# Attention with an int8 feed-forward layer: group 1's scores stacked, other banks at the start, new placement tables

## Chip, cores and metric

One core of one Trainium2 chip. Times are device microseconds of one execution; the result compares medians of runs taken on the same chip. An engine's busy time and its waits come from the trace of one profiled execution.

## What is computed

Eight sequences of 512 tokens with 512 features go through attention with 16 query heads, 4 key/value heads of 32 features each, a residual with layer norm, a feed-forward product in int8 (x and the weight are rounded per token and per output), and a second residual with layer norm:

```python
q = (x @ Wq).reshape(B, S, HQ, HEAD_DIM).transpose(0, 2, 1, 3)
scores = jnp.einsum('bhqd,bhkd->bhqk', q, k) / jnp.sqrt(jnp.asarray(HEAD_DIM, dtype=x.dtype))
attn = jax.nn.softmax(scores, axis=-1)
out = jnp.einsum('bhqk,bhkd->bhqd', attn, v)
x = _layernorm(x + _L0_attn_ref(x, L0_attn_Wq, L0_attn_Wk, L0_attn_Wv, L0_attn_Wo), axis=-1)
x_q = jnp.clip(jnp.round(x / x_scale), QMIN, QMAX).astype(jnp.int8)
acc = jnp.einsum('bnd,od->bno', x_q.astype(jnp.int32), w_q.astype(jnp.int32))
x = _layernorm(x + _L0_ffn_ref(x, L0_ffn_weight, L0_ffn_bias), axis=-1)
```

## The kernel before

**Batches, groups, units.** A batch is one sequence. Its 16 heads are four groups (i = 0 to 3), each of four heads (j), one per key/value head. A group has four steps (kt), one per 128 keys, and a step has four units, one per head: 64 units (u) make a batch's segment. In each unit, `scores_t` makes the transposed scores of one head (512 queries by 128 keys) in `st_bank`, ScalarE takes their exp into `probs`, and per step `pv` multiplies four heads by v into `o_bank`. GpSimd adds the exps of a group's four steps into `prob_sum` (`add_probs`, twelve additions a group), and `sums` reduces them on PE to the softmax's divisors in `z_bank`.

**Maxima ahead.** The row maxima have to be known before. 24 units ahead of its use, `scores` makes the same scores untransposed, from the stacked pieces in `q_stack` and `k_stack` (96 rows: high and low parts of three products), alternating between two banks of `s_bank`; VectorE takes one maximum over 512 columns per unit (`row_maxima`). A group's 16 maxima are turned on PE (`max_t`), split in two parts by ScalarE and VectorE (`max_hi`, `max_lo`), and sent by SyncE into two more rows of `q_stack` (`stack_max`).

**Precision.** Products are made of high and low parts: x, the weights, q, k and the attention output o each have a ScalarE copy (high) and a VectorE subtraction (low), so a projection is twelve products. Queries and keys then go through SyncE or GpSimd transfers, twelve per projection, into the stacks (`stack_heads`, L357).

**The start.** Batch 0 has nothing ahead of it. Its first 16 pairs of score tiles (`first_scores`, groups 0 and 1; a pair is two heads and 128 queries) are made directly from the unstacked parts, six products of 32 rows each, with one maximum over 1024 columns (`first_maxima`). Eight pairs come before the first segment, eight in its units 0 to 7. In the segment the FFN weight is prepared too: a maximum on VectorE, rounding on ScalarE, a turn on PE (`weight_transpose`), by the tables WEIGHT_DVE, WEIGHT_ROUND_ACT and WEIGHT_T_PE.

**What sets the order.** Every engine runs its own list, written in one pass over units. The tables MIDDLE (batches 1 to 6), FIRST (batch 0) and LAST (batch 7) say behind which unit a step stands on which engine: `front_pe`, `front_act` and `front_dve` place the projections of the next batch, `sums_pe` the divisors, `turn_sp` the transfer that turns the rounded x, `ffn_pe` the feed-forward product of the batch before. Between engines there are only semaphores, so a step whose input is late holds up all that stands behind it on its engine. x of the next batch is turned tile by tile on PE (entries 0 to 3 of `front_pe`) in one bank, `front_bank`: a tile waits until the one before it has been copied and subtracted.

**The end.** Batch 7's output projection needs all four groups. `last_out_proj` makes the products of groups 0 and 1 of tiles 0 to 2 in units 45, 47 and 58, the rest after the segment, and adds the residual by an fp32 product with the identity, at the end of each tile. Then the steps of layer norm, rounding, feed-forward and the second norm follow in an order computed by `last_tail` from LAST_STEPS.

Of the kernel before, what the change touches and what calls it, by code (L numbers as in the profile page):

```python
# [9 lines left out]
ALU = mybir.AluOpType  # L10
# [3 lines left out]
P = 128  # L14
# [29 lines left out]
FIRST_Q1_PASSES, FIRST_Q2_PASSES = (range(0, 7), range(7, 12)), (range(0, 6), range(6, 12))  # L44
FIRST_V_PE = (2, 4, 5)
FIRST_AT = dict(v_act=5, vt_pe=6, vt_act=6, max_pe=0, max_act=0, max_dve=0, stack_act=4)
# [5 lines left out]
WARM = (5, 3, 2)  # L52
PV_AT = (15, 19, 23, 23, 28, 28, 39, 39, 48, 50, 54, 55, 62, 63, 72, 72)
# [3 lines left out]
    front_pe={Q3: (0, 1, 2, 3), 0: (6,), 1: (10,), 2: (13,), 3: (17,), K: (19, 21), Q0: (23, 24, 26, 27), V: (31, 32), VT: (34,), Q1: (35, 36), Q2: (44, 46)},  # L57
    front_act={Q3: 3, 0: 6, 1: 10, 2: 15, 3: 17, K: 21, Q0: 27, V: 32, VT: 32, Q1: 36, Q2: 48},
    front_dve={Q3: 5, 0: 7, 1: 11, 2: 15, 3: 17, K: 21, Q0: 27, Q1: 37, Q2: 50},
    sums_pe=(5, 19, 37, 53),  # L60
    inv_act=(7, 18, 37, 53),
    correct_dve=(8, 19, 38, 53),
    scale_dve=(8, 23, 39, 55),
    norm_dve=(9, 31, 41, 57),
    max_pe=(10, 25, 42, 58),
    max_hi_act=(10, 25, 44, 58),
    max_lo_dve=(10, 25, 44, 60),
    o_hi_act=(11, 32, 43, 62),
    o_lo_dve=(13, 34, 46, 63),
    wo_pe=((10, 12, 16), (18, 19, 20, 21), (33, 34), (39, 41, 43)),  # L70
    load_sp=(3, 17, 32, 35),
    res1_dve=(16, 21, 33, 43),
    stats1_dve=(17, 22, 34, 44),
    rstd1_pool=(22, 25, 39, 47),
    norm1_act=(18, 24, 36, 46),
    maxx_dve=(19, 26, 37, 48),
    round_act=(19, 27, 38, 48),
    unround_act=(19, 30, 38, 49),
    turn_sp=(19, 33, 45, 46),
    bias_pool=(31, 36, 43, 54),  # L80
    load_x_sp=(0, 1, 4, 8),
    ffn_pe=(29, 35, 49, 57),
    rescale_dve=(31, 35, 49, 58),
    res2_dve=(32, 36, 52, 60),
    stats2_dve=(32, 38, 52, 61),
    rstd2_pool=(35, 46, 57, 63),
    norm2_act=(35, 46, 55, 63))
FIRST = dict(
    front_pe={Q3: (7, 9), 0: (10,), 1: (11,), 2: (12,), 3: (14,), K: (15, 16, 17, 20), Q0: (24, 25), V: (28, 30), VT: (36,), Q1: (40, 41, 43), Q2: (48, 49)},
    front_act={Q3: 9, 0: 10, 1: 10, 2: 12, 3: 13, K: 22, Q0: 25, V: 32, VT: 37, Q1: 45, Q2: 52},  # L90
    front_dve={Q3: 9, 0: 9, 1: 11, 2: 13, 3: 14, K: 23, Q0: 28, Q1: 47, Q2: 53},
    sums_pe=(17, 21, 38, 52),
    inv_act=(15, 21, 38, 53),
    correct_dve=(8, 23, 40, 54),
    scale_dve=(8, 24, 41, 55),
    norm_dve=(10, 28, 49, 63),
    max_pe=(8, 25, 42, 58),
    max_hi_act=(8, 25, 41, 60),
    max_lo_dve=(14, 25, 44, 60),
    o_hi_act=(20, 30, 48, 62),  # L100
    o_lo_dve=(11, 36, 50, 63),
    load_x_sp=(0, 3, 6, 7))
# [40 lines left out]
WO_HI_ACT = (3, 4, 5, 9)  # L143
WEIGHT_DVE = (5, 21, 28, 38)
WEIGHT_ROUND_ACT = (7, 24, 30, 40)
WEIGHT_T_PE = (7, 27, 34, 47)
WEIGHT_CLIP_DVE = (16, 28, 34, 48)
WEIGHT_INT_ACT = (16, 28, 38, 51)
WEIGHT_LOAD_SP = (3, 4, 19, 30)
SPREAD = dict(diagonal=39, spread=54, copy=63)  # L150

LAST_WO_PE = (45, 47, 58)

LAST_STEPS = dict(res1=1, rstd1=5, norm1=1, maxx=5, round=4, bias=10, xqt=1, xq=4, ffn=2, rescale=10, res2=11, rstd2=25, norm2=50)
LAST_TILE = 2
LAST_PV = {12: 61, 13: 62, 14: 63}
# [1236 lines left out]
```

## Time and profile before

| | us |
|---|---|
| three runs, median (lowest to highest) | 776.2 (775.01 to 777.05) |
| the profiled execution | 776.91 |
| its span in the trace | 774.8 |
| TensorE (PE) busy | 735.2, 95% |
| VectorE (DVE) busy | 599.2, 77% |
| GpSimd (POOL) busy | 600.2, 77% |
| ScalarE (ACT) busy | 484.5, 63% |

The first exp of the eight segments is at 31.3, 125.3, 214.5, 304.2, 393.8, 483.2, 573.2 and 663.5 us. The last one is at 739.8, and some 35 us of tail follow. A row of the timeline gives the start in the span, the duration, engine, line, operation, output and inputs, the count of equal instructions that were merged, and in brackets the idle time before it with the engine and tile that ended it. An fp32 product is two instructions in the trace. SPq is SyncE issuing transfers. PEclk is the granted share of the TensorE clock, 1.00 for 2.4 GHz and 0.50 for 1.2 GHz.

### The profile page before, as it was taken

The page shows a single profiled execution, that of the slowest core. Times are in us where ns is not written, and L with a number is a line of the kernel's source. Part 1 is how long each engine was busy: PE and PEld are TensorE (multiplying, and loading weights), DVE is VectorE, ACT ScalarE, POOL GpSimd, SP SyncE. Part 2 cuts the span into 40 slices and gives each one's busy share as a digit, 9 for nine tenths or more (in the row PEclk, how much of TensorE's full clock was granted, in tenths as well). Part 3 has the DMA queues.
Part 4 walks back from the last instruction along what each step waited for, and adds up shares of the span by engine and source line. Part 5 has one row for each costly group of instructions (what it writes and reads, how often), then busy time and mean ns, then how long its engine had stood idle before and what let it go on. Part 6 is the DMA issues. An engine that isn't in the chain of part 4 may idle for free.

```text
span 774.8 us, 12361 instructions
## 1 busy us (share of the span) xinstructions
PE 735.2 (95%) x3706; PEld 431.1 (56%) x3733; DVE 599.2 (77%) x1067; ACT 484.5 (63%) x881; POOL 600.2 (77%) x698
## 2 busy tenths in 40 slices
PE   8989999999999998999999999999989999998993
PEld 7555555666356654566456664666546664554441
DVE  3766778778987798877987699877978779778446
ACT  4255756656765576666766567665766657666735
POOL 5458678687995898868985979958987779879935
PEclk9998999999999999999999999999999999999998
DMA  7541323233342333233331432423232333021111
GB/s 211 133 138 39 83 52 107 53 87 89 83 124 50 88 86 120 57 79 96 86 114 49 101 89 64 123 62 98 72 120 50 86 102 86 29 63 51 54 55 55
DMA packets 56577, 65.58 MB, mean 85 GB/s; under 512 B 25664, under 2 KB 27712, under 8 KB 56512
## 3 DMA queue, kind: packets, MB, share of 16 engines
q1 hardware_dynamic: 55664, 62.68, 29.9%
q0 software_dynamic: 784, 2.10, 1.1%
q8 instruction: 31, 0.51, 0.3%
q14 instruction: 34, 0.28, 0.1%
q10 hardware_dynamic: 64, 0.02, 0.0%
HBM read 20.71 MB, written 8.39 MB: 38 GB/s over the span
## 4 chain that ended last, share of the span: by engine, by line
PE 54%; POOL 11%; SPq 10%; issue 10%; DVE 7%; DMA 3%; POOLq 3%; ACT 3%; DVEq 0%; ACTq 0%
PE s_bank L440 10%; PE front_bank L390 9%; POOL prob_sum L1192 9%; PE oz_bank L496 9%; PE st_bank L477 9%; SPq L357 9%; PE tail_bank L390 8%; PE oz_bank L522 3%; DVE row_max L983 2%; PE front_bank L397 2%; POOLq L1208 2%; PE tail_bank L599 2%; DMA xq_sb<-round_sb 1%; POOLq L1206 1%; ACT probs L779 1%
## 5 line engine op out<-in xcount | busy, mean ns | idle before, releaser
L779 ACT ACTIVATE probs<-st_bank 128x512 f32<-128x512 f32 x512 | 295.4, 595 | 163.9 <-PE st_bank L477 154.9
L983 DVE TENSOR_REDUCE row_max<-s_bank 128x1 f32<-128x512 f32 x480 | 316.9, 679 | 45.3 <-PE s_bank L440 44.8
L1192 POOL TENSOR_TENSOR prob_sum<-prob_sum,probs 128x512 f32<-128x512 f32 x248 | 311.3, 1284 | 2.7 <-ACT probs L779 2.7
L440 PE MATMUL s_bank<-k_stack,q_stack 96*128 96x512 f32 x480 | 214.3, 446 | 7.3 <-DVE row_max L983 5.5
L1192 POOL TENSOR_TENSOR prob_sum<-probs 128x512 f32<-128x512 f32 x128 | 161.5, 1285 | 66.7 <-ACT probs L779 35.1
L477 PE MATMUL st_bank<-q_stack,k_stack 98*128 98x512 f32 x512 | 205.9, 404 | 2.8 <-ACT probs L779 2.2
L440 PEld LDWEIGHTS s_bank<-k_stack,q_stack 96*128 96x128 f32 x480 | 90.8, 189 | 121.8 <-DVE row_max L983 65.0
L496 PE MATMUL oz_bank<-probs,v_tok 128*32 128x512 f32 x1024 | 130.8, 605 | 0.0
L477 PEld LDWEIGHTS st_bank<-q_stack,k_stack 98*128 98x128 f32 x512 | 97.7, 191 | 26.4 <-ACT probs L779 10.9
L496 PEld LDWEIGHTS oz_bank<-probs,v_tok 128*32 128x32 f32 x1024 | 23.5, 109 | 53.7 <-issue 43.6
L1204 POOL TENSOR_TENSOR rs<-mv,small 128x1 f32<-128x1 f32 x64 | 12.1, 189 | 52.3 <-DVE mv L1040 52.2
L390 PE MATMUL tail_bank<-wo_hi,o_hi 128*128 128x512 f32 x116 | 48.0, 414 | 0.0
L390 PE MATMUL front_bank<-x_hi,wq_hi 128*128 128x512 f32 x116 | 46.8, 403 | 0.0
L390 PE MATMUL tail_bank<-wo_hi,o_lo 128*128 128x512 f32 x116 | 45.8, 395 | 0.0
L390 PE MATMUL front_bank<-x_lo,wq_hi 128*128 128x512 f32 x116 | 45.8, 395 | 0.0
L390 PE MATMUL tail_bank<-wo_lo,o_hi 128*128 128x512 f32 x116 | 45.7, 394 | 0.0
L390 PE MATMUL front_bank<-x_hi,wq_lo 128*128 128x512 f32 x116 | 45.5, 392 | 0.0
L1207 POOL TENSOR_TENSOR rs<-rs,small 128x1 f32<-128x1 f32 x64 | 35.1, 548 | 10.8 <-issue 2.0
L1010 DVE SCALAR_TENSOR_TENSOR oz_bank<-oz_bank,inv_sum 128x512 f32<-128x512 f32 x32 | 22.3, 696 | 24.5 <-ACT inv_sum L787 24.5
L1035 DVE TENSOR_TENSOR y_sb<-tail_bank,y_sb 128x512 f32<-128x512 f32 x28 | 19.2, 687 | 27.4 <-DMA y_sb<-in_L_attn_x 22.4
L522 PE MATMUL oz_bank<-prob_sum,ones 128*32 128x512 f32 x248 | 32.9, 601 | 4.1 <-POOL prob_sum L1192 4.0
L1217 POOL TENSOR_TENSOR x_tok<-x_tok,bias 128x512 f32<-128x512 f32 x28 | 36.1, 1288 | 0.0
(188 smaller groups left out, 1004.5 us busy)
## 6 DMA issues: line engine op xcount, KB each, us to landing
q_stack<-q_parts SPq DMA_DIRECT2D x348, 64.0 KB, 2.0
x_tok<-in_L_attn_x SPq DMA_DIRECT2D x36, 256.0 KB, 3.0
y_sb<-in_L_attn_x SPq DMA_DIRECT2D x28, 256.0 KB, 2.7
out<-z_sb SPq DMA_DIRECT2D x28, 256.0 KB, 2.0
k_stack<-k_parts SPq DMA_DIRECT2D x84, 64.0 KB, 2.0
q_stack<-o_lo SPq DMA_DIRECT2D x24, 64.0 KB, 2.0
probs<-in_L_attn_Wq SPq DMA_DIRECT2D x1, 1024.0 KB, 8.2
prob_sum<-in_L_attn_Wo POOLq DMA_DIRECT2D x4, 256.0 KB, 4.3
```

Source lines behind the costliest of these rows:

```text
L357: eng.dma_start(dst[r * HEAD:(r + 1) * HEAD, j, :].bitcast(F32), part[j * HEAD:(j + 1) * HEAD, :]).then_inc(done, 16)
L390: last = nc.tensor.matmul(dst, left(c), right(c), start=(n == 0), stop=(n == PASSES - 1), skip_group_check=True)
L440: nc.tensor.matmul(s_bank[:, qt % 2, :], q_stack[0:STACK, i, j, qt * P:(qt + 1) * P], k_stack[0:STACK, p, j, :], start=True, stop=True).th ...
L477: nc.tensor.matmul(st_bank[:, j % 2, :], k_stack[0:STACK_M, p, j, kt * P:(kt + 1) * P], q_stack[0:STACK_M, i, j, :], start=True, stop=True ...
L496: last = nc.tensor.matmul(o_bank[rows, :], v_tok[:, p, kt, rows], probs[:, kt, j, :], start=(kt == 0), stop=(kt == QT - 1), skip_group_che ...
L522: last = nc.tensor.matmul(z_bank[j * HEAD:(j + 1) * HEAD, :], ones[:, 0:HEAD], prob_sum[:, j, :], start=True, stop=True, skip_group_check= ...
L779: nc.scalar.activation(probs[:, kt, j, :], st_bank[:, j % 2, :], ACT.Exp, scale=SCALE).then_inc(exp_done, 1)
L983: nc.vector.tensor_reduce(row_max[:, i % 2, j * QT + qt:j * QT + qt + 1], s_bank[:, qt % 2, :], AX_X, ALU.max).then_inc(max_done, 1)
L1010: nc.vector.scalar_tensor_tensor(out=z_bank, in0=z_bank, scalar=-1.0, in1=inv_sum[:], op0=ALU.mult, op1=ALU.mult).then_inc(correct_done, 1)
L1192: nc.gpsimd.tensor_tensor(prob_sum[:, j, :], first, probs[:, kt, j, :], ALU.add).then_inc(sum_done, 1)
L1207: nc.gpsimd.tensor_tensor(rs[:, t, 1:2], rs[:, t, 0:1], small[:, 0:1], ALU.pow)
L1217: nc.gpsimd.tensor_tensor(xn, xn, bias[:], ALU.add).then_inc(xb_done, 1)
```

## The change

1. Group 1's scores in the first segment are made by `scores`, two per unit in units 0 to 7, in place of eight direct pairs. The direct pairs of group 0 go through `oz_bank`, `st_bank` and `s_bank`, then `oz_bank` and `s_bank` in turn.
2. Q1's last five products stand behind the fourth direct pair; Q2's products are split in four, two quarters of them in units 0 and 1, and Q2's copy and subtraction in unit 1. Four calls of `warm` are added, with a count of 0.
3. Tiles 1 and 3 of batch 1's x are turned in `z_bank`, with their own waits.
4. In the last batch GpSimd no longer adds a group's fourth step; `sums` takes the fourth addend on PE. The residual products are placed apart from the output products (`last_pieces`), `last_sums(0)` goes into unit 63, and the bias is added into a tile of its own.
5. All tables of placement get new numbers, and so do PV_AT, WEIGHT_* and LAST_STEPS.
6. The two transfers of group 0's negated maxima wait each for its own half.

```diff
-FIRST_Q1_PASSES, FIRST_Q2_PASSES = (range(0, 7), range(7, 12)), (range(0, 6), range(6, 12))
+FIRST_Q1_PASSES, FIRST_Q2_PASSES = (range(0, 7), range(7, 12)), (range(0, 3), range(3, 6), range(6, 9), range(9, 12))
+FIRST_Q2_PE = (0, 1)
-WARM = (5, 3, 2)
+WARM = (5, 3, 2, 0, 0, 0, 0)
-    sums_pe=(5, 19, 37, 53),
+    sums_pe=(6, 19, 37, 53),
-    turn_sp=(19, 33, 45, 46),
+    turn_sp=(24, 33, 42, 47),
-WEIGHT_DVE = (5, 21, 28, 38)
-WEIGHT_ROUND_ACT = (7, 24, 30, 40)
-WEIGHT_T_PE = (7, 27, 34, 47)
+WEIGHT_DVE = (8, 19, 22, 37)
+WEIGHT_ROUND_ACT = (7, 19, 30, 41)
+WEIGHT_T_PE = (9, 21, 33, 45)
...
         def leads_of(b, p, u):
             if b == 0 and u < FIRST_PAIRS:
-                places = ()
+                places = (UNITS // GROUPS + 2 * u, UNITS // GROUPS + 2 * u + 1)
...
+        def bank_of_front(b, f):
+            return z_bank if b == 1 and f in (1, 3) else front_bank
...
         def pair_of(n):
-            return n // (2 * QT), n % QT, 2 * (n // QT % 2), (s_bank, st_bank if n < QT else oz_bank)[n % 2]
+            return n % QT, 2 * (n // QT), (oz_bank, st_bank, s_bank)[n] if n < 3 else (oz_bank, s_bank)[(n - 3) % 2]
...
             def first_scores(n):
-                wait(pe, max_done, 2 * (n - 1 - (n == QT + 1)))
+                if n >= 3:
+                    pe.wait_ge(max_done, 2 if n == 3 else 2 * (n - 1))
...
             def sums(b, i):
+                if is_last(b):
+                    pe.wait_ge(sum_done, adds_before(b, i) + 2 * NKV)
+                    pe.wait_ge(exp_done, b * UNITS + (i + 1) * QT * NKV)
+                    addends = (prob_sum[:], probs[:, QT - 1])
...
             for n in range(QT):
                 first_scores(n)
-                if n == 0:
-                    front_job(0, Q1, first_bank[Q1], None, FIRST_Q1_PASSES[1], FIRST_PASS_ORDER[Q1])
+            front_job(0, Q1, first_bank[Q1], None, FIRST_Q1_PASSES[1], FIRST_PASS_ORDER[Q1])
...
-            for t in range(QT - 1):
-                last_out_proj(t, 2, 3)
-            last_out_proj(QT - 1, 0, 3)
+            for u in range(UNITS, UNITS + 16):
+                last_pieces(u)
```

PE at the beginning of the first segment, before: `st_bank` are the transposed scores, `s_bank` and `oz_bank` the direct pairs of group 1, `front_bank` the turned maxima and V's products.

```order
L477 MATMUL st_bank<-q_stack,k_stack 128x512
L454 MATMUL s_bank<-o_hi,o_lo 128x512 x6
L530 MATMUL front_bank<-ident,row_max 8x128
L477 MATMUL st_bank<-q_stack,k_stack 128x512
L454 MATMUL oz_bank<-o_hi,o_lo 128x512 x6
```

The same place after:

```order
L494 MATMUL st_bank<-q_stack,k_stack 128x512
L457 MATMUL s_bank<-k_stack,q_stack 128x512 x2
L556 MATMUL front_bank<-ident,row_max 8x128
L400 MATMUL tail_bank<-x_hi,wq_hi 128x512
L400 MATMUL tail_bank<-x_lo,wq_hi 128x512
L400 MATMUL tail_bank<-x_hi,wq_lo 128x512
L494 MATMUL st_bank<-q_stack,k_stack 128x512
L457 MATMUL s_bank<-k_stack,q_stack 128x512 x2
```

A unit has two stacked products instead of six direct ones, and a quarter of Q2's products (`tail_bank`) stands in it.

SyncE in a middle batch, before, from the transfer of the first maxima to the second turned tile (`DMA_TRANSPOSE`):

```order
L1306 DMA q_stack<-neg_max 1x16x128 x2
L1312 DMA y_sb<-in_L_attn_x 128x512
L1322 DMA_TRANSPOSE xq_sb<-round_sb 128x4x128
L357 DMA k_stack<-k_parts 32x512 x12
L1306 DMA q_stack<-neg_max 1x16x128 x2
L357 DMA q_stack<-q_parts 32x512 x12
L1312 DMA y_sb<-in_L_attn_x 128x512
L1322 DMA_TRANSPOSE xq_sb<-round_sb 128x4x128
```

After:

```order
L1355 DMA q_stack<-neg_max 1x16x128 x2
L1361 DMA y_sb<-in_L_attn_x 128x512
L367 DMA k_stack<-k_parts 32x512 x12
L1371 DMA_TRANSPOSE xq_sb<-round_sb 128x4x128
L1355 DMA q_stack<-neg_max 1x16x128 x2
L1361 DMA y_sb<-in_L_attn_x 128x512
L367 DMA q_stack<-q_parts 32x512 x12
L1371 DMA_TRANSPOSE xq_sb<-round_sb 128x4x128
```

K's stack now stands ahead of the first turned tile, and the residual's load (`y_sb`) ahead of Q0's stack.

PE at the end of the last segment, before: `oz_bank<-prob_sum` and `oz_bank<-probs,ones` are the last group's sums.

```order
L477 MATMUL st_bank<-q_stack,k_stack 128x512
L496 MATMUL oz_bank<-probs,v_tok 32x512 x4
L510 MATMUL oz_bank<-prob_sum,ones 32x512 x4
L510 MATMUL oz_bank<-probs,ones 32x512 x8
L496 MATMUL oz_bank<-probs,v_tok 32x512 x4
L390 MATMUL front_bank<-wo_hi,o_hi 128x512
```

After:

```order
L637 MATMUL tail_bank<-w_int,xq_sb 128x512 x4
L494 MATMUL st_bank<-q_stack,k_stack 128x512 x2
L527 MATMUL oz_bank<-prob_sum,ones 32x512 x4
L527 MATMUL oz_bank<-probs,ones 32x512 x8
L513 MATMUL oz_bank<-probs,v_tok 32x512 x4
L400 MATMUL tail_bank<-wo_hi,o_hi 128x512
```

Two of the probability-value steps and the feed-forward product stand earlier, and tile 3's output products (`tail_bank`) come first behind the sums.

## Rows read from the trace of the kernel before

**Rows 1.** Stretches: start and end; length; busy us (count) per engine; PEclk, DMA share, GB/s.

```profile
25.00:26.00 1.00, 1.00 (x4) 0.81 (x3) 1.00 (x1) 0.00 (x0) 0.98 (x2) 0.50 0.54 152
...
304.20:393.80 89.60, 87.34 (x444) 51.63 (x447) 73.99 (x134) 58.99 (x108) 73.39 (x85) 1.00 0.32 87
...
663.50:740.50 77.00, 72.88 (x365) 37.04 (x369) 52.79 (x97) 51.95 (x96) 67.59 (x77) 1.00 0.20 55
```

**Rows 2.** Timeline of PE at the start: start us, us, engine line op.

```profile
21.37 0.97 PE L454 MATMUL st_bank<-o_hi,q_parts 32*128 32x512 f32 x6 [0.70 <-DVE row_max L990]
...
30.59 0.40 PE L477 MATMUL st_bank<-q_stack,k_stack 98*128 98x512 f32 x1
...
46.94 0.47 PE L440 MATMUL s_bank<-k_stack,q_stack 96*128 96x512 f32 x1 [0.56 <-DVE row_max L990]
```

**Rows 3.** Timeline of DVE at the start.

```profile
22.45 1.23 DVE L990 TENSOR_REDUCE row_max<-st_bank 128x2 f32<-128x1024 f32 x1
...
31.41 0.69 DVE L961 TENSOR_TENSOR o_lo<-tail_bank,o_lo 128x512 fp32r<-128x512 f32 x1 [0.48 <-ACT o_lo L733]
...
43.45 0.69 DVE L1082 TENSOR_REDUCE x_scale<-y_sb 128x1 f32<-128x512 f32 x1 [1.73 <-DMA y_sb<-in_L_ffn_weight]
...
47.52 1.29 DVE L983 TENSOR_REDUCE row_max<-s_bank 128x1 f32<-128x512 f32 x2 [0.72 <-PE s_bank L440]
```

**Rows 4.** Timeline of SyncE's issues at the start.

```profile
24.29 15.39 SPq L357 DMA_DIRECT2D q_stack<-o_lo  x24
...
40.35 0.46 SPq L1326 DMA_DIRECT2D y_sb<-in_L_ffn_weight  x1
```

**Rows 5.** Timeline of PE, batch 1's x, first step, first K product.

```profile
51.13 0.66 PE L397 MATMUL front_bank<-ident,x_tok 128*128 128x128 f32 x4 [1.00 <-DVE q_parts L961]
...
58.17 1.11 PE L397 MATMUL front_bank<-ident,x_tok 128*128 128x128 f32 x4
...
60.07 1.94 PE L496 MATMUL oz_bank<-probs,v_tok 128*32 128x512 f32 x8
61.93 0.55 PE L390 MATMUL front_bank<-x_hi,wkv_hi 128*128 128x512 f32 x1
```

**Rows 6.** Waits of PE over the span: total us, times, longest us.

```profile
PE s_bank L440 <- DVE row_max L983: 5.5, 16, 0.6
PE oz_bank L522 <- POOL prob_sum L1192: 4.0, 5, 1.1
PE tail_bank L599 <- DMA xq_sb<-round_sb: 2.4, 3, 1.0
```

**Rows 7.** Timeline of SyncE in a middle batch.

```profile
335.05 8.26 SPq L357 DMA_DIRECT2D k_stack<-k_parts  x12
```

**Rows 8.** Timeline of PE, last batch and its end.

```profile
701.79 0.50 PE L477 MATMUL st_bank<-q_stack,k_stack 98*128 98x512 f32 x1 [1.87 <-ACT probs L779]
...
717.83 0.27 PE L538 MATMUL oz_bank<-ident,row_max 128*16 128x128 f32 x1 [1.06 <-DVE row_max L983]
...
741.46 1.90 PE L510 MATMUL oz_bank<-probs,ones 128*32 128x512 f32 x16
...
749.39 0.47 PE L390 MATMUL front_bank<-wo_hi,o_hi 128*128 128x512 f32 x1 [0.79 <-DVE o_lo L1028]
...
749.93 0.40 PE L390 MATMUL front_bank<-wo_hi,o_lo 128*128 128x512 f32 x1
750.17 1.02 PE L552 MATMUL front_bank<-x_tok,ident 128*128 128x512 f32 x2
...
751.26 0.39 PE L390 MATMUL s_bank<-wo_lo,o_hi 128*128 128x512 f32 x1
```

**Rows 9.** Timeline of ACT, the same wait.

```profile
700.44 0.81 ACT L821 ACTIVATE x_tok<-y_sb,rs 128x512 f32<-128x512 f32 x1 [4.25 <-POOL rs L1209]
```

**Rows 10.** Timeline of DVE, first and last statistics of the end.

```profile
751.23 0.70 DVE L1038 BATCH_NORM_STATS2 stats<-front_bank 128x6 f32<-128x512 f32 x1 [1.98 <-PE front_bank L552]
...
769.94 0.18 DVE L1040 BATCH_NORM_AGGREGATE mv<-stats 128x2 f32<-128x6 f32 x1
```

More of the change, by code:

```diff
@@ L88 @@
-FIRST = dict(
[L89 to L102, printed above, removed]
@@ L427, in front_in_turn @@
                         pe.wait_ge(front_hi, place(0, VT) + 1)
-                front_job(b, f, front_bank, k_parts, share(part, parts) if f >= K and f != VT else range(PASSES))
+                front_job(b, f, bank_of_front(b, f), k_parts, share(part, parts) if f >= K and f != VT else range(PASSES))
             def scores(b, p, i, j, qt):
@@ L518, in sums @@
                 wait(pe, o_lo_done, b * GROUPS + i)
-                pe.wait_ge(sum_done, (b * GROUPS + i + 1) * ADDS)
-                for j in range(NKV):
-                    last = nc.tensor.matmul(z_bank[j * HEAD:(j + 1) * HEAD, :], ones[:, 0:HEAD], prob_sum[:, j, :],
-                                            start=True, stop=True, skip_group_check=True)
+                if b == 0 and i == 0:
+                    pe.wait_ge(front_lo, SPLITS + 4)
+                if is_last(b):
+                    pe.wait_ge(sum_done, adds_before(b, i) + 2 * NKV)
+                    pe.wait_ge(exp_done, b * UNITS + (i + 1) * QT * NKV)
+                    addends = (prob_sum[:], probs[:, QT - 1])
+                else:
+                    pe.wait_ge(sum_done, (b * GROUPS + i + 1) * ADDS)
+                    addends = (prob_sum[:],)
+                for n, addend in enumerate(addends):
+                    for j in range(NKV):
+                        last = nc.tensor.matmul(z_bank[j * HEAD:(j + 1) * HEAD, :], ones[:, 0:HEAD], addend[:, j, :],
+                                                start=(n == 0), stop=(n == len(addends) - 1), skip_group_check=True)
                 last.then_inc(z_done, 1)
@@ L549, in out_proj, with last_residual @@
                 if numbers.stop == PASSES:
-                    if is_last(b):
-                        pe.wait_ge(x_tok_in[t], B * 16 + 16)
-                        last = nc.tensor.matmul(bank, ident[:], x_tok[:, t, :], start=False, stop=True, skip_group_check=True)
                     last.then_inc(wo_done, 1)
+            def last_residual(t):
+                pe.wait_ge(x_tok_in[t], B * 16 + 16)
+                nc.tensor.matmul(last_sets[t]["sum"], ident[:], x_tok[:, t, :], start=False, stop=False, skip_group_check=True)
             def take_tail_bank():
@@ L651, in segment @@
                             front_in_turn(b if f == Q3 else b + 1, f, units.index(u), len(units))
+                    for n in range(2):
+                        if b == 0 and u == FIRST_Q2_PE[n]:
+                            front_job(0, Q2, first_bank[Q2], None, FIRST_Q2_PASSES[2 + n])
                     if b == 0 and u in FIRST_V_PE:
```

257 lines of the change are left out of this document (150 added, 107 removed).

## The prediction

> **What bounds the kernel now.** I read the totals by stage first, then the engines' rows in order of time at the three places where the change moves work, then the table of waits. TensorE sets the pace: in one middle batch it is busy 87.34 of 89.60 us, in the last batch 72.88 of 77.00 [rows 1]. So about 2.2 us of each of the six middle batches and 4.1 us of the last are idle; the rest falls only if work goes or runs at the higher clock. The start differs: in the row of 25 to 26 us the granted clock is 0.50, that is 1.2 GHz in place of 2.4 [rows 1], after PE had waited 0.70 us for a VectorE maximum between two direct pairs [rows 2]. Then I ask which chain ends last there. SyncE issues 24 transfers of Q1 and Q2 pieces in one go, 24.29 to 39.68, and only then the first tile of the FFN weight, at 40.35 [rows 4]; VectorE waits 1.73 us for it, until 43.45 [rows 3]. That chain outlasts the products, and it decides how much a faster first group can give.
>
> **Part 1: group 1's direct scores become stacked scores.** Before, eight units of the first segment run from 30.59 to 46.94 on PE [rows 2], 16.35 us, each with a direct pair (six products, one maximum over 1024 columns). After, a unit has two stacked products and two maxima over 512 columns. On VectorE 16 single maxima cost 16 x 0.645 = 10.3 us (two take 1.29 [rows 3]); the eight double ones, at 1.23, cost 9.8 [rows 3]. So VectorE gains nothing in work. The gain is in when it starts: with three bank pairs the wait of 0.70 goes, the rest of Q1's products goes behind the fourth pair, Q1's lower half is formed after four maxima as before, and I put the fourth pair maximum 1.1 us earlier, at 21.35 instead of 22.45 [rows 3].
>
> From there I add VectorE's own rows: 21.35 + 1.2 (its maximum) + 0.69 (Q1's lower half) + 0.6 (lower half of the negated maxima, with its wait) + 4 x 1.14 (pairs 4 to 7) = 28.4; + 4 x 0.645 (units 0 and 1) + 0.5 (second negated maxima) + 0.7 (Q2's lower half, now inside unit 1) = 32.2. Twelve more maxima end at 39.9, where before the group ended near 46.8. That would be 7 us.
>
> But those 7 us are not all kept. Q2's lower half ends at 32.2; before it ended at 31.41 + 0.69 = 32.10 [rows 3]. SyncE's last 12 transfers (0.641 each, 15.39 / 24) therefore still end at 39.9, and the weight tile, 3.1 us from issue to use (40.35 to 43.45), still comes at 43.0. The new tables put its maximum behind unit 8 instead of 5 on VectorE, but the rounding of it stays in unit 7 on ScalarE and the turn of it goes to unit 9 on PE. So ScalarE stands from about 40.5 with the exps queued behind it, and PE with it. 43.0 + 1.0 (maximum, scale, reciprocal) + 0.7 (rounding) + 0.7 (turn) = 45.4. One exp and one unit later, at 46.4, x's first tile is turned; before, at 51.13 [rows 5]. Gain there: 4.7 us, where cover from the transfer ends.
>
> **Part 2: batch 1's x through two banks.** Before, four tiles share one bank: PE waits 1.00 us before the first, and from the first (51.13) to the fourth (58.17) pass 7.0 us, to the first K product (61.93) 10.8 us [rows 5]. After, tiles 1 and 3 go to the other bank; tile 1 waits for nobody, tiles 2 and 3 wait for a copy and a subtraction (about 1.6 us) that overlap each other: 4.2 us. Then four units of scores (0.9 each at 1.2 GHz, 3.6) and two probability-value steps, of which one was in this stretch before (1.94 at 1.2 GHz [rows 5], half of it at 2.4): 2 to 3.9 us. K begins at about 57.8, 4.1 earlier, with one such step (1.0) done beforehand. **Start: -5 us**, bounds -2.5 (the low clock lasts until K) and -8 (the weight tile comes when VectorE is ready). The four new calls for dummy products have a count of 0, and before had none there either, so that part of the change does nothing.
>
> **Part 3: the tables of the middle batches.** PE's work is the same; only waits can move. The table of waits prices them for the whole run: 4.0 us in five waits for the last GpSimd sum, 5.5 in sixteen for a row maximum, 2.4 in three for the turned tile [rows 6]. The first sum on PE moves from unit 5 to 6 (0.6 us of scores lie between), and the statistics that hold GpSimd up before its last sums move from unit 61 to 60: most of the 4.0 goes. VectorE's rescale moves from 58 to 59 and the two steps behind it fall beside two probability-value steps: a part of the 5.5 goes. Against it: SyncE now issues K's stack ahead of the first turned tile. K's stack starts at 335.05 and takes 8.26 us [rows 7], so the turn follows at 343.3 and lands near 345.8, about when PE reaches unit 30. The second turned tile sits behind the same transfers as before. **Middle: -3.5 us for six batches**; bounds -7 (all waits for sums and half of the others) and +4 (0.7 us of new wait in each).
>
> **Part 4: the last batch.** Twelve sums leave GpSimd; PE adds the fourth addend itself, 3 x 0.9 = 2.7 us (two such addends are busy for 1.90, their end under the next step [rows 8]). In return two waits should go: 1.87 us for an exp, whose engine stood behind GpSimd's rstd [rows 8, 9], and 1.06 us for a maximum behind the same queue: 2.9. The residual products (0.85 each: 750.17 to 751.26 less one product of 0.24 [rows 8]) move ahead of the last group: 3.4 us that stood between the last output products now stand before them, and the 0.79 us wait for the lower half of o goes under them. The first of the final products moves from 749.39 by 2.7 + 3.4 - 2.9 - 0.8 = +2.4, but its tile then lacks only 0.7 us instead of 1.55. VectorE starts the final statistics at 752.6 instead of 751.23 and, with the tiles now ready together and its own work unchanged, needs 18.4 instead of 18.9 us to the last one (769.94 + 0.18 [rows 10]). **Last: +0.8 us**, bounds -2 and +3.
>
> **Sum.** The profiled execution took 776.91 us; -5 - 3.5 + 0.8 = -7.7 gives 769.2. It lies 0.7 above the median of the three runs, 776.2, so against the median: 768.5 us.
>
> **The rivals.**
> - **More is kept.** VectorE is early and the weight tile too, or the x stage loses its waits entirely: start -8, middle -5.5, last +0.5 gives 763.2. For it: in unit 8 no other engine needs the tile. Against it: the order on SyncE.
> - **The clock eats the start.** Between the direct pairs and the stacked scores PE gets no more work than before, and it will stand from 41.5 to 45. Some 48 products of 512 columns lie between the first transposed score and unit 8: 48 x 0.24 [rows 8] = 11.5 us at 2.4 GHz, beside 12.7 of VectorE, but 23 at 1.2. At the low clock all through, x's first tile comes near 50 and the start keeps 1 us: 776.2 - 1 - 3.5 + 0.8 = 772.5. For it: 0.50 in the row of 25 to 26 [rows 1]. The Trainium skill, "TensorE: Matmul & The Clock Gate", section "A second HAM failure mode: psum-queue depth-cycling", tells of a kernel that cycles through PSUM banks with short idle gaps between groups of products and so keeps falling to the low clock, which speaks against pairs in three bank pairs; by that rule the time would be these 772.5. The trace agrees so far that the clock fell right after such pairs.
> - **A new wait in the middle, slower.** If K's lower half comes a unit later than I think, the turned tile behind K's 8.26 us of issues holds PE up in unit 30 and, through the queue, again in unit 35. From 1.3 us per batch on (7.7 / 6) the gain is gone; at 2.0 the time is 768.5 + 12 = 780.5. For it: transfers on SyncE stand nose to tail there [rows 7]. Against it: K's products end a unit earlier, and the landing has some 0.5 us of room.
>
> **How the numbers follow.** My forecast has 0.52 (its own range 765 to 772), more kept 0.16, the clock 0.20, the new wait 0.12. A measurement of this kernel can tell 0.3%, 2.3 us. Faster: 0.52 + 0.16 + half of the clock's case, 0.10 = 0.78. Same: the other half 0.10 and 0.02 of the new wait = 0.12. Slower: 0.10. The range leaves out the far half of "more is kept" and the slower case: 762.5 to 775.5.
>
> **What would show it.** Step 1: the weight tile's maximum on VectorE still begins near 43 us, and PE stands before its turn; the first x tile is turned near 46.4. Step 2: first to fourth tile 4 to 5 us, first K product near 58. Step 3: middle batches last 89.0 instead of 89.6 us, with no wait for GpSimd's last sum. Step 4: the two long waits of the last batch are gone, and the final statistics begin 1 to 2 us later against the batch's start. Wrong would be: a weight tile that comes at 40, a middle batch that is longer, or a last batch that is shorter by more than 3 us.

## The result, and the profile after

The changed kernel took 766.2 us (765.29 to 766.39, four runs) beside 776.2 us of the kernel before (three runs): ratio 0.9879, 95% interval 0.9853 to 0.9905. On another chip it was 766.0 beside 776.7, ratio 0.9846 (0.9818 to 0.9875). Medians leave out executions in a slower state at a lower clock, such as a fourth one of the kernel before at 788.94 us. A ratio is taken over all the remaining runs and can differ by up to 0.002 from the quotient of two medians. The forecast was 768.5. The profiled execution of after has a span of 763.43 us, 11.4 less than before (774.80). By ScalarE's first exp of each batch, the two profiles part as follows.

| stretch | before, us | after, us | change | forecast |
|---|---|---|---|---|
| start to batch 1's first exp | 125.25 | 115.14 | -10.1 | -5 |
| batches 1 to 6 | 538.28 | 534.94 | -3.3 | -3.5 |
| batch 7's first exp to the end | 111.27 | 113.35 | +2.1 | +0.8 |

The two profiled executions lie 11.6 us apart (776.91 and 765.29), the medians 10.0: about 1.6 us of this table comes from which executions were profiled.

Stretches of after that answer to [rows 1]: start and end; length; busy us (count) of PE, PEld, DVE, ACT, POOL; PEclk, DMA share, GB/s.

```profile
25.00:26.00 1.00, 1.00 (x10) 0.47 (x6) 0.59 (x1) 0.00 (x0) 0.67 (x1) 1.00 0.58 201
...
45.00:55.00 10.00, 8.11 (x49) 4.48 (x48) 6.63 (x11) 6.32 (x13) 8.99 (x8) 1.00 0.47 126
...
293.40:382.70 89.30, 87.40 (x450) 52.17 (x450) 74.16 (x134) 58.28 (x109) 73.33 (x86) 1.00 0.32 87
```

The clock column first: 1.00 where [rows 1] had 0.50, and 1.00 all through the x stage. In the middle batch PE's busy time is that of before; only what lies between has shrunk (1.9 us idle instead of 2.3).

Timeline of after at the start, PE, then DVE, ACT and SP (start us, us, engine line op; in brackets the wait ahead of it and for whom).

```profile
15.88 0.96 PE L471 MATMUL oz_bank<-o_hi,q_parts 32*128 32x512 f32 x6
...
26.43 0.50 PE L494 MATMUL st_bank<-q_stack,k_stack 98*128 98x512 f32 x1 [0.43 <-DMA q_stack<-neg_max]
...
44.48 0.66 PE L656 MATMUL tail_bank<-ident,y_sb 128*128 128x128 f32 x4 [0.89 <-ACT y_sb L900]
...
45.44 0.60 PE L407 MATMUL front_bank<-ident,x_tok 128*128 128x128 f32 x4
...
48.85 0.66 PE L407 MATMUL oz_bank<-ident,x_tok 128*128 128x128 f32 x4 [0.54 <-DVE x_lo L1005]
...
52.77 1.92 PE L513 MATMUL oz_bank<-probs,v_tok 128*32 128x512 f32 x16 [0.61 <-DVE neg_max L1049]
54.62 0.50 PE L400 MATMUL front_bank<-x_hi,wkv_hi 128*128 128x512 f32 x1
```

```profile
20.37 1.22 DVE L1037 TENSOR_REDUCE row_max<-oz_bank 128x2 f32<-128x1024 f32 x1
...
41.58 0.69 DVE L1030 TENSOR_REDUCE row_max<-s_bank 128x1 f32<-128x512 f32 x1 [0.99 <-PE s_bank L457]
42.22 0.69 DVE L1129 TENSOR_REDUCE x_scale<-y_sb 128x1 f32<-128x512 f32 x1
```

```profile
43.22 0.58 ACT L776 CAST q_parts<-front_bank 128x512 fp32r<-128x512 f32 x1 [3.08 <-PE front_bank L400]
43.70 0.72 ACT L900 ACTIVATE y_sb<-y_sb,x_scale 128x512 f32<-128x512 f32 x1
```

```profile
39.16 0.59 SPq L1375 DMA_DIRECT2D y_sb<-in_L_ffn_weight  x1
```

The first direct pair starts at 15.88, in the profile of before at 16.76, and ahead of it PE's order is unchanged: 0.9 of the 10.1 us is how the two executions began, and times of the start are better compared from that pair on. The fourth pair's maximum starts at 20.37 (22.45 in [rows 3]). x's first tile is turned at 45.44 (51.13 in [rows 5]), the fourth 3.4 us behind it (7.0 before), and K begins at 54.62 (61.93), with two probability-value steps done in 1.92 us where before one took 1.94. VectorE takes the weight tile's maximum with no wait, though only just: the tile lands 3.0 us behind its issue, at 42.2, and VectorE is free for it then. What PE waits for at 44.48 is ScalarE's rounding of that tile, which stands behind a copy of Q3 that had itself waited 3.08 us for PE.

PE's waits over the whole span of after (total us, times, longest), the answer to [rows 6], then those of its six middle batches (115 to 650 us) and one of the middle batches of before (125 to 663 us), and SyncE in a middle batch, the answer to [rows 7]:

```profile
PE s_bank L457 <- DVE row_max L1030: 7.2, 21, 0.5
...
PE tail_bank L637 <- DMA xq_sb<-round_sb: 2.1, 5, 0.7
PE oz_bank L548 <- POOL prob_sum L1238: 1.7, 7, 0.3
```

```profile
PE s_bank L457 <- DVE row_max L1030: 5.5, 15, 0.5
...
PE oz_bank L548 <- POOL prob_sum L1238: 1.1, 5, 0.3
```

```profile
PE s_bank L440 <- DVE row_max L983: 4.9, 14, 0.6
```

The waits for GpSimd's sums and for the turned tile in [rows 6] all lie in the middle batches.

```profile
323.63 7.48 SPq L367 DMA_DIRECT2D k_stack<-k_parts  x12
331.22 1.23 SPq L1371 DMA_TRANSPOSE xq_sb<-round_sb  x1
```

And the end, PE and DVE, the answer to [rows 8] and [rows 10]:

```profile
737.56 0.79 PE L400 MATMUL front_bank<-wo_hi,o_hi 128*128 128x512 f32 x1
...
744.03 0.60 PE L623 MATMUL st_bank<-ident_half,x_tok 128*128 128x128 f16 x4 [3.12 <-ACT x_tok L877]
745.33 1.89 PE L637 MATMUL st_bank<-w_int,probs 128*128 128x512 bf16 x4 [0.69 <-ACT probs L889]
```

```profile
738.86 0.70 DVE L1085 BATCH_NORM_STATS2 stats<-front_bank 128x6 f32<-128x512 f32 x1 [2.33 <-PE front_bank L400]
...
758.57 0.18 DVE L1087 BATCH_NORM_AGGREGATE mv<-stats 128x2 f32<-128x6 f32 x1
```

The last four FFN products take 1.89 us behind a wait of 3.12; from the first of the final statistics to the last it is 19.9 us (18.9 before).

### The profile page after: what moved, and what is told of

Its sections match the earlier page's. It is cut to its first block, busy times and chain, and to the rows that moved or that the text cites. A ratio compares the mean times of both kernels' runs of the same rounds, so it can differ in the third digit from the quotient of the medians.

```text
span 763.4 us, 12353 instructions
## 1 busy us (share of the span) xinstructions
PE 730.5 (96%) x3725; PEld 429.9 (56%) x3725; DVE 601.8 (79%) x1075; ACT 480.7 (63%) x881; POOL 585.3 (77%) x686
## 4 chain that ended last, share of the span: by engine, by line
PE 52%; SPq 11%; POOL 11%; DVE 8%; issue 8%; ACT 5%; DMA 2%; POOLq 2%; DVEq 0%; ACTq 0%
SPq L367 10%; PE s_bank L457 9%; PE oz_bank L513 9%; POOL prob_sum L1238 8%; PE st_bank L494 8%; PE tail_bank L400 8%; PE front_bank L400 7%; DVE row_max L1030 4%; PE oz_bank L548 4%; ACT probs L825 2%; DMA xq_sb<-round_sb 2%; PE front_bank L407 2%; PE tail_bank L637 1%; POOLq L1254 1%; POOL x_tok L1266 1%
## 5 line engine op out<-in xcount | busy, mean ns | idle before, releaser
L1030 DVE TENSOR_REDUCE row_max<-s_bank 128x1 f32<-128x512 f32 x496 | 327.4, 681 | 65.2 <-PE s_bank L457 63.8
L1238 POOL TENSOR_TENSOR prob_sum<-prob_sum,probs 128x512 f32<-128x512 f32 x236 | 296.3, 1284 | 0.0
L457 PEld LDWEIGHTS s_bank<-k_stack,q_stack 96*128 96x128 f32 x496 | 93.2, 188 | 120.7 <-issue 51.8
L513 PE MATMUL oz_bank<-probs,v_tok 128*32 128x512 f32 x1024 | 128.4, 601 | 0.9 <-DVE neg_max L1049 0.6
L770 ACT CAST x_hi<-front_bank 128x512 fp32r<-128x512 f32 x27 | 15.8, 587 | 28.3 <-PE front_bank L407 28.3
```

Source lines behind the costliest of these rows:

```text
L457: nc.tensor.matmul(s_bank[:, qt % 2, :], q_stack[0:STACK, i, j, qt * P:(qt + 1) * P], k_stack[0:STACK, p, j, :], start=True, stop=True).th ...
L513: last = nc.tensor.matmul(o_bank[rows, :], v_tok[:, p, kt, rows], probs[:, kt, j, :], start=(kt == 0), stop=(kt == QT - 1), skip_group_che ...
L1030: nc.vector.tensor_reduce(row_max[:, i % 2, j * QT + qt:j * QT + qt + 1], s_bank[:, qt % 2, :], AX_X, ALU.max).then_inc(max_done, 1)
L1238: nc.gpsimd.tensor_tensor(prob_sum[:, j, :], first, probs[:, kt, j, :], ALU.add).then_inc(sum_done, 1)
```

## The experiments

Each ratio is to the kernel before, measured beside it. e1 to e4 share one chip (kernel before 778.9 us), e5 to e11 another (776.7, for e9 to e11 776.8), and e12 ran on a third (778.1). Differences to the changed kernel are taken on one chip; on the first one e3 stands in for it.

**What holds the start: the weight tile (e3).** On SyncE:

```diff
             for i in FIRST_BY_HEAD[1:]:
+                if i == 2:
+                    load_weight(0)
                 for j in range(NKV):
```

> The changed kernel with the first tile of the FFN weight issued on SyncE between the transfers of Q1 and Q2 instead of behind them, some 8 us earlier. By part 1 of the prediction this tile sets the end of the start: with it early, VectorE's maximum of it no longer waits, PE turns the weight tile 1 us or more earlier (43.4 instead of 44.5), and the time is 765.0. Rival: in the trace of the changed kernel the tile is no longer waited for; ScalarE copies Q3 (43.22) right ahead of rounding the weight, and that copy waits for PE's own products: 766.2 within 0.4, PE's turn still at 44.5.

767.97 us, ratio 0.9858 (0.9830 to 0.9885): no gain over 0.9846 or 0.9879. SP, DVE and PE of e3, on the timeline:

```profile
30.61 0.59 SPq L1375 DMA_DIRECT2D y_sb<-in_L_ffn_weight  x1
```

```profile
42.91 0.68 DVE L1129 TENSOR_REDUCE x_scale<-y_sb 128x1 f32<-128x512 f32 x1
```

```profile
45.21 0.66 PE L656 MATMUL tail_bank<-ident,y_sb 128*128 128x128 f32 x4 [0.89 <-ACT y_sb L900]
```

The tile is issued 8.6 us earlier, and PE turns it 0.7 us later; this execution's first direct pair was 0.8 us later, too (16.69). Counted from the first pair, the maximum begins 26.2 us behind it (26.3 in the changed kernel) and PE's turn 28.5 (28.6). The rival holds: the transfer alone no longer gates, since VectorE gets to the tile no sooner.

**Stacked scores or the clock (e6, e12).** e6 gives back parts 1 and 2 of the change: the direct pairs of group 1, their banks, and the places of the products of Q1, Q2 and V. e12 adds dummy products to it.

```diff
-                places = (UNITS // GROUPS + 2 * u, UNITS // GROUPS + 2 * u + 1)
+                places = ()
...
+                    if b == 0 and u < FIRST_PAIRS:
+                        first_scores(FIRST_PAIRS + u)
```

> The changed kernel with group 1 scored in direct pairs again, in two bank pairs, and Q1, Q2 and V placed as before; x through two banks and all other tables stay changed. By part 1 of the prediction the stacked scores bring x's first tile forward by 4.7 us; the trace has 5.7 (51.13 to 45.44). Theory: with direct pairs x's first tile is back near 51 and the time is the changed kernel's + 5.5 us. Rival: what counts is the x stage alone, since the weight tile and the queue of transfers hold the start anyway: + 1 us or less.

```diff
             for n in range(QT):
+                if n == 3:
+                    for _ in range(3):
+                        nc.tensor.matmul(front_bank[:, 2 * P:3 * P], ones[:], ones[:], start=True, stop=True)
                 first_scores(n)
...
+            nc.tensor.matmul(front_bank[:, 2 * P:3 * P], ones[:], ones[:], start=True, stop=True)
             first_scores(QT)
```

> The run with group 1 in direct pairs (e6) again, now with three dummy products of 128 columns in PE's wait of 0.70 us ahead of the fourth pair and one ahead of the fifth. In e6 the clock was 0.50 from about 22.9 to 32.6 us and x's first tile was turned at 52.5, 7.1 us later than in the changed kernel; its time was 3.4 us over it. This tells stacked scores from the clock. Theory: direct pairs cost by themselves, since six products and one maximum of 1024 columns take turns; with the clock held, x's first tile comes near 49.5 (before: 51.1) and the time is still 2 us over the changed kernel's. Rival: the low clock was all of it, x's first tile is back near 46 and the time is the changed kernel's within 0.7 us.

e6 took 769.27 us, ratio 0.9892 (0.9864 to 0.9920), 3.3 us over the changed kernel, between theory and rival; its profiled execution was the slowest of its five. e12 took 769.09, ratio 0.9894 (0.9859 to 0.9928). Stretch and timeline of PE in e6, then in e12:

```profile
24.00:26.00 2.00, 2.00 (x7) 1.40 (x6) 0.96 (x2) 0.27 (x1) 1.98 (x3) 0.50 0.59 161
```

```profile
52.52 0.60 PE L406 MATMUL front_bank<-ident,x_tok 128*128 128x128 f32 x4
```

```profile
24.00:26.00 2.00, 2.00 (x11) 1.13 (x7) 1.39 (x3) 0.27 (x1) 1.98 (x4) 1.00 0.53 144
```

```profile
37.51 1.23 DVE L1031 TENSOR_REDUCE row_max<-s_bank 128x2 f32<-128x1024 f32 x1
39.77 1.23 DVE L1031 TENSOR_REDUCE row_max<-oz_bank 128x2 f32<-128x1024 f32 x1 [1.04 <-PE oz_bank L467]
```

```profile
49.54 0.60 PE L406 MATMUL front_bank<-ident,x_tok 128*128 128x128 f32 x4
```

With the clock held, x's first tile comes at 49.54, where 49.5 was expected. From the first direct pair (16.30 in e6, 16.64 in e12) it is 36.2 us in e6, 32.9 in e12 and 29.6 in the changed kernel: 3.3 us for the clock and 3.3 for the old start. Of the latter, 2.7 us have passed when the first transposed score starts (13.2 us behind the first pair in e12, 10.6 in the changed kernel). But six products of Q2, 1.4 us, stand ahead of that point in e12 and behind it in the changed kernel; without them it is 1.3 us for the order ahead of the segment, and 2.0 for the direct pairs in it. There PE is busy without a gap (10.00 of 10 us from 34 to 44 in e12), and the rows of DVE show VectorE waiting a microsecond for it between two pairs. So the theory holds in the trace as to x's first tile. In time it is not settled: the ratios of e6 and e12 do not differ, their executions spread over 3 and 7 us, and the changed kernel did not run on e12's chip.

**x in two banks (e2) and the clock of that stage (e7).** In e2 the x stage of the changed kernel goes back to one bank; e7 is the kernel before with dummy products.

```diff
-            return z_bank if b == 1 and f in (1, 3) else front_bank
+            return front_bank
```

> The changed kernel with batch 1's x turned through one bank again, at the units it had before. Theory: the waits between the four tiles are what lets the granted clock fall, so both come back together: first to fourth tile 6 to 7 us instead of 3.4, clock 0.50 for some microseconds, K's first product near 59 to 60 instead of 54.6, and 766.2 + 4.5 = 770.7 us. Rival 1 (the prediction's sizes): only the waits come back, 2.8 us, and the clock stays: 769.0. Rival 2: later work of the first batch fills the hole: 766.2 within 0.7.

```diff
+                    if b == 1 and f < K:
+                        pe.wait_ge(max_done, 2 * 2 * FIRST_PAIRS)
+                        for _ in range(4):
+                            nc.tensor.matmul(z_bank[:, 0:P], ones[:], ones[:], start=True, stop=True)
```

> The kernel before with four dummy products of 128 columns (0.9 us at full clock) ahead of each of the four tiles of batch 1's x, where PE waits 0.5 to 1.0 us. It prices the low clock of the x stage by itself: 0.50 from 55.3 to 62.1 us in the profile before. Theory: the clock stays at 1.00, the 6.2 us of work between 55.25 and 61.93 takes some 3.5, and the time is 2.3 us under the kernel before. Rival: VectorE's and ScalarE's copies of the tiles set that stage, not PE's clock: no change within 0.5 us, the last tile again 7 us behind the first.

e2: 769.84 us, ratio 0.9883 (0.9859 to 0.9907), 1.9 us over e3. PE's timeline and the clock of the stage in e2:

```profile
45.66 0.60 PE L407 MATMUL front_bank<-ident,x_tok 128*128 128x128 f32 x4
...
47.88 0.66 PE L407 MATMUL front_bank<-ident,x_tok 128*128 128x128 f32 x4 [1.16 <-DVE x_lo L1001]
...
52.21 0.66 PE L407 MATMUL front_bank<-ident,x_tok 128*128 128x128 f32 x4 [0.68 <-DVE x_lo L1001]
...
56.54 0.50 PE L400 MATMUL front_bank<-x_hi,wkv_hi 128*128 128x512 f32 x1
```

```profile
45.00:57.00 12.00, 8.22 (x51) 4.64 (x50) 6.53 (x11) 6.46 (x14) 10.77 (x10) 1.00 0.44 119
```

The waits come back (6.6 us from the first tile to the fourth), the low clock does not. So rival 1 has the mechanism; K is 1.9 us late, and the time 1.9 us longer instead of 2.8.

e7: 774.47 us, ratio 0.9975 (0.9949 to 1.0001): a gain of 2.2 by the medians, but the interval of the ratio just reaches no change. In e7 the clock holds, and K begins 8.5 us behind x's first tile (50.48), not 10.8 as in [rows 5]: the 2.3 us of the theory, though first and fourth tile still lie 6.5 us apart:

```profile
56.00:58.00 2.00, 2.00 (x19) 1.60 (x22) 1.61 (x4) 0.81 (x2) 2.00 (x2) 1.00 0.43 106
```

```profile
58.94 0.50 PE L390 MATMUL front_bank<-x_hi,wkv_hi 128*128 128x512 f32 x1
```

**The tables of the middle (e1, e5, e11), beside the changed kernel again (e8).** e1 takes MIDDLE of before, e5 MIDDLE and PV_AT of before, e11 moves one probability-value step:

```diff
-PV_AT = (15, 15, 21, 23, 28, 28, 39, 39, 47, 50, 54, 55, 62, 62, 72, 72)
+PV_AT = (15, 19, 21, 23, 28, 28, 39, 39, 47, 50, 54, 55, 62, 62, 72, 72)
```

> The changed kernel with the table of the middle batches as it was before; the start, the first and the last batch stay changed. By part 3 of the prediction the new table is worth 3.5 us over six batches; the two profiles give 3.2 (538.3 us from batch 1's first exp to batch 7's before, 534.9 after). So: 766.2 + 3.3 = 769.5 us, middle batches near 89.6 again, and PE's waits for GpSimd's last sum back at some 4 us in five. Rival: the middle is shorter because batch 1 enters it with less left over from the start, not because of its table: 766.2 within 0.7, and the batches stay at 89.1.

> The changed kernel itself, beside the others on this chip, as the measure that the other three are held against. Both readings expect the same: 0.988 of the kernel before.

> The changed kernel with the table of the middle batches and the table of the probability-value steps (PV_AT) both as they were before. The first run, which gave back only the first of the two, lost 13 us, four times the forecast. Theory: the two tables belong together, and the loss was the old order beside the new places of the probability-value steps; with both given back the middle is the one of before, 89.6 us per batch, and the time is the changed kernel's + 3.3 us. Rival: the old order does not fit what the new start leaves over (GpSimd's queue): then the batches stay at 91 to 92 us and the time at + 13.

> The changed kernel with one number changed: the second probability-value step back from unit 15 to unit 19, in every batch. Giving back both tables cost 3.6 us in the first batch, of which 1.3 came with a low clock in the start of that execution. Theory: the other 2.2 come from this one step, which in the changed kernel fills a wait of PE behind batch 1's x: first batch 90.4 instead of 88.2 us, middle batches as they are (89.2), time 2.2 us over the changed kernel. Rival 1 (the prediction, which counted the step as 1.0 us of work done beforehand and nothing else): + 1 us or less. Rival 2: the place of this step in the middle batches is what lost 13 us beside the old table: then the middle batches grow too, by a microsecond or more each.

e1 took 780.92 us, ratio 1.0017 (0.9998 to 1.0037): the whole gain lost, and four times the 3.3 us that both readings had as their most. e5: 772.33, 0.9930 (0.9906 to 0.9955), 6.3 over the changed kernel. e11: 770.54, 0.9916 (0.9890 to 0.9943), 4.5 over it. The six middle batches of each profile, from batch 1's first exp to batch 7's:

| | PV_AT before | PV_AT after |
|---|---|---|
| MIDDLE before | 538.3 (before), 538.2 (e5) | 549.8 (e1) |
| MIDDLE after | not run; 539.4 with one of its four old entries (e11) | 534.9, 535.2 (changed, e8) |

3.3 us is what both tables give together, and e1 measured a mismatch, not the table: the new places of the steps beside the old MIDDLE are worse than neither change. In e11 a single step costs the middle 4.4 us and the first batch 1.0 (89.2 instead of 88.2). In the first batch rival 1 holds. The middle batches grow as rival 2 says, but by 0.7 us each, less than its microsecond; 1.8 us of the 4.4 stand in PE's waits for the turned tile (3.9 instead of 2.1). PE's waits from 126 to 645 us in e1, then in e5:

```profile
PE s_bank L457 <- DVE row_max L1030: 7.0, 18, 0.8
PE oz_bank L548 <- POOL prob_sum L1238: 5.8, 5, 1.2
```

```profile
PE oz_bank L548 <- POOL prob_sum L1238: 4.7, 5, 1.1
PE s_bank L457 <- DVE row_max L1030: 3.7, 11, 0.5
```

The wait for GpSimd's sums comes back with MIDDLE of before, in both, and is the largest row of e5. It does not explain e5's middle alone: against the changed kernel it is 3.6 us more, other rows are less, and all of PE's listed waits in these windows add up to 9.5 us in e5 and 8.3 there. Of the 11.6 us by which e1's middle is longer than e5's, these two rows hold 4.4. The other 7 stand in no row of waits but in PE's busy time (533.5 us in e1's six middle batches, 525.8 in e5's), with the same products, equally long in the mean, at the same clock of 1.00. In the trace a product's end is modelled and overlaps the next start, so a short pause counts as busy, and e1 seems to have many of them more; why the new places of the steps make them beside the old table stays open.

e5's first batch is 3.6 us longer than the changed kernel's. Units 0 to 4 account for 1.3, where the clock fell in that execution, the slowest of its eight; e11's step gives 1.0; the other 1.3 stay open. Its stretches and PE's timeline:

```profile
27.18 0.50 PE L494 MATMUL st_bank<-q_stack,k_stack 98*128 98x512 f32 x1 [0.55 <-DMA q_stack<-neg_max]
...
28.44 0.37 PE L556 MATMUL front_bank<-ident,row_max 128*8 128x128 f32 x1 [0.29 <-DVE row_max L1037]
```

```profile
29.00:30.00 1.00, 1.00 (x4) 0.76 (x3) 0.77 (x2) 0.18 (x1) 0.00 (x0) 0.50 0.48 121
```

**The end (e4, e9, e10).** e4 puts dummy products into PE's wait of 3.12 us; e9 undoes the change of the last batch; e10 is e4 with three dummies more at the start.

```diff
                 last_out_proj(t, 3, 4)
+            for _ in range(12):
+                nc.tensor.matmul(z_bank[:, 0:P], ones[:], ones[:], start=True, stop=True)
```

> The changed kernel with 12 dummy products of 128 columns (2.7 us at full clock) in PE's wait of 3.12 us between the last output product and the first turn of the final tail. Theory: behind that wait the clock is at 1.2 GHz and the four FFN products of a tile take 1.89 instead of 1.04 us, which sets the pace of 3.0 us per tile; with the dummies the clock stays, a tile takes about 2.5 us, VectorE needs 18.3 instead of 19.9 us from its first final statistics to the last, and the time is 764.6. Rival: VectorE and ScalarE set that pace anyway, or the clock falls in the next gaps: 766.2 within 0.4.

765.68 us, ratio 0.9830 (0.9802 to 0.9858), 2.3 us under e3. PE and DVE of e4:

```profile
748.63 1.04 PE L637 MATMUL st_bank<-w_int,probs 128*128 128x512 bf16 x4 [0.79 <-ACT probs L891]
```

```profile
742.25 0.70 DVE L1087 BATCH_NORM_STATS2 stats<-front_bank 128x6 f32<-128x512 f32 x1 [2.33 <-PE front_bank L400]
...
759.90 0.18 DVE L1089 BATCH_NORM_AGGREGATE mv<-stats 128x2 f32<-128x6 f32 x1
```

The four products are back at 1.04 us, and the final statistics take 17.8 us instead of 19.9. The theory holds.

```diff
-    sums_pe=(6, 20, 37, 52),
+    sums_pe=(7, 22, 38, 57),
...
-                if is_last(b):
-                    pe.wait_ge(sum_done, adds_before(b, i) + 2 * NKV)
...
+            for t in range(QT - 1):
+                last_out_proj(t, 2, 3)
+            last_out_proj(QT - 1, 0, 3)
```

> The changed kernel with the last batch as it was before: its table, the twelve GpSimd additions, the residual products behind the last output products, and the order of the final steps. The prediction put the change of the last batch at +0.8 us; the profiles give +2.0 (from batch 7's first exp to the end 113.35 us after, 111.26 before), of which the dummies in the tail took back 2. Theory: undone, the last batch takes 111.3 us again and the time is 2.0 us under the changed kernel (764.0). Rival (the prediction): 0.8 us under it. Second rival: the old last batch leans on the old middle, and is not shorter behind the new one.

766.21 us, ratio 0.9870 (0.9841 to 0.9899): 0.2 over the changed kernel. From batch 7's first exp to the end e9 takes 113.53 us, the changed kernel 113.35. As the second rival has it, the old last batch is not shorter behind the new middle; that it leans on the old one is not shown. Of the 2.3 us by which this stretch is longer than in the kernel before, 0.7 come behind the first final statistics, where the clock fell (19.6 us to the last ones instead of 18.9), and 1.5 ahead of them, where the granted clock was 0.83 from 680 to 690 us. Its final FFN products, on PE's timeline:

```profile
744.98 1.04 PE L619 MATMUL st_bank<-w_int,probs 128*128 128x512 bf16 x4 [0.69 <-ACT probs L868]
...
747.68 1.89 PE L619 MATMUL st_bank<-w_int,probs 128*128 128x512 bf16 x4 [0.69 <-ACT probs L868]
```

```diff
             first_scores(QT + 3)
+            for _ in range(2):
+                nc.tensor.matmul(st_bank[:, 1, 0:P], ones[:], ones[:], start=True, stop=True)
```

> The changed kernel with dummy products in three waits of PE: two of 128 columns ahead of the first transposed score (wait 0.43 us), one ahead of the second transposed maximum (0.33 us), and the twelve in the final tail. In one of the profiles with the same start the clock fell to 0.50 for 3.6 us right after these two waits (0.55 and 0.29 us there), and unit 4 came 1.3 us later. Theory: the clock now holds in the start in every execution and in the tail, and the time is 2 to 2.5 us under the changed kernel, with a smaller spread. Rival: the dummies in the start stand in the way of the scores and cost 0.5 us where the clock would have held anyway: 1.5 us under the changed kernel, as with the tail alone.

765.26 us, ratio 0.9852 (0.9827 to 0.9877), 0.7 us under the changed kernel, which is within its spread (764.35 to 767.66): neither the theory's 2 to 2.5 nor the rival's 1.5. The mean clock of its four executions was 0.995 to 0.997; in six of the changed kernel it was 0.987 twice, 0.991 once and 0.994 three times. On e4's chip all four executions of e3 were at 0.987 or 0.988, and there the dummies gave 2.3. So the low clock of the tail seems not to come in every execution, which would make the dummies worth less in the median of this chip; only the profiled one shows where it lay. The start was no faster for its dummies (first batch 88.2 us as without them).

## Why the prediction came out as it did

- **The side and the range held; the forecast was 2.3 us too long.** The sizes inside erred by more, in both directions, so that the sum came this near is partly luck. Given back one part at a time on one chip, the parts cost 3.3 us (e6), 6.3 (e5) and 0.2 (e9), and on the first chip 1.9 (e2): 11.7 together, beside a gain of 10.7.
- **Start: -5 was mis-sized, -10.1 at batch 1's first exp, -9.2 from the first pair on.** Two steps failed. First, "the weight tile, 3.1 us from issue to use, still comes at 43.0" as the end of the chain. The time was right (26.3 us behind the first pair, forecast 26.2), but e3 shows that issuing the tile 8.6 us earlier gives nothing: another chain ended at the same moment. By the rows it is PE's own order of products, through the copy of Q3 (43.22 above); no run moves that copy. So x's first tile came where it was forecast, a gain of 4.8 us from the first pair on instead of 4.7, by luck as to the cause. Second, "VectorE gains nothing in work. The gain is in when it starts": true of VectorE, but PE is spared work. In e12 a direct pair takes 0.96 us on PE, where two stacked products mostly take 0.63 to 0.65 in the timeline of after, and VectorE stands a microsecond between pairs. The trace of before had it too: PE was busy for all of 31 to 40 us. By e12 the pairs are 2.0 us of the gain, and the order ahead of the segment 1.3.
- **x's stage: the waits right, the clock wrong.** Two banks were put at 4.2 us from first to fourth tile and took 3.4; one bank costs 1.9 us at K (e2). But the way from there to K was priced with "four units of scores (0.9 each at 1.2 GHz)" and with 3.6 us for the two steps, near the upper end of "2 to 3.9 us" (57.8 less 46.4, 4.2 and 3.6). The clock was 1.00, and K began at 54.62 instead of 57.8. The units took 3.5 us all the same (49.27 to 52.77), now in part by waits for VectorE, 0.61 us of it in the row above; the term that was too large is that of the steps, which took 1.9. In the kernel before, the low clock of this stage alone was worth 2.3 us at K (e7). The one step done beforehand was worth its 1.0 us (e11).
- **The rest of the first batch.** Of the 10.1 us, 0.9 lies ahead of the first pair, 6.4 stand at K, and 1.0 is the step done ahead; the other 1.8 collect behind K, and no run takes them apart.
- **Middle: -3.5, measured -3.3.** In the middle batches the wait for GpSimd's sums fell from 4.0 to 1.1 us, as put; e5 brings it back. "A part of the 5.5" of row-maximum waits did not go: 4.9 us became 5.5 there, and 7.2 in 21 over the span. With the turned tile (2.4 to 2.1) the waits fell by 2.6 of the 3.3 us. And the prediction wrote the gain to the table of placement, when it needs the places of the probability-value steps as well: the new places with the old table make the middle 15 us longer than both together (e1), the new table with one old place 4.4 (e11).
- **Last: +0.8, +2.1 in the profiles.** The two long waits went (the longest one left is 0.9), and the final statistics began 1.1 us later against the batch's start (1.4 forecast). The step that failed is "needs 18.4 instead of 18.9 us": it took 19.9, since PE was through with its products 2.1 us behind the first statistics (4.6 before), which left it a wait of 3.12 us, and the clock fell behind it; with dummies it is 17.8 (e4). And by e9 the change of the last batch, beside the new middle, is worth nothing that can be measured.
- **The rivals.** "More is kept" (763.2) came nearest of them in time, by other means than it named. The new wait behind K's stack did not come: the turned tile is issued at 331.22, 37.8 us into its batch (39.2 forecast), and PE's waits for turned tiles came to 2.1 us, 2.4 before. "The clock eats the start" failed for the profiled execution, where the granted clock was 1.00 from 16 to 64 us; in e6 it was 0.50 for some ten microseconds, and in e5's profile it fell at the changed start too. The Trainium skill, "TensorE: Matmul & The Clock Gate", section "A second HAM failure mode: psum-queue depth-cycling", tells of cycling through PSUM banks with short idle gaps that brings the low clock again and again; the rows of e6, with two bank pairs, show one such fall, those of after, with three, none.

## What to carry to other kernels

Before naming a transfer as what sets a stage's end, look at what else the engine waiting for it would still wait for: here ScalarE's copy ahead of the same work waited for PE. Price stretches at both clocks and ask which waits the change removes, since a shorter wait can give back the clock of the microseconds behind it. Tables that place work are to be tried together: one of a matched pair can cost several times what both bring (13 us in e1 beside 3.3).

## What the runs showed of the hardware

- The same order of work ran at either clock. At the changed start, waits of 0.43 and 0.33 us left it at 1.00, and 0.55 and 0.29 us in another execution were followed by 0.50 for 3.6 us. In e9 the clock fell at the second final tile, while the same order kept 1.04 us per tile to the end in the profile of before.
- A gap alone does not tell: one-bank waits of 1.16 and 0.68 us (e2) left the clock at 1.00, where the same stage before, with 0.94 and 0.66 behind a first one of 1.00, was at 0.50 behind them.
- With dummy products in a wait the clock stayed at 1.00 behind it wherever they were tried (e4, e7, e10, e12; at the start of e10 it had stayed without them, too), and no run was slower for them.
